# A mixture of 15 experts on blocks of routed pairs of all batches in place of every token

**Profiler page.** One profiled execution on the slowest core, in us unless ns is written; L12 is line 12 of the kernel. 1 busy time (PEld: TensorE's weight loads), 2 busy tenths in 40 slices (PEclk: granted clock), 3 DMA queues, 4 the chain that ended last, 5 costly groups with the idle time before them and its releaser, 6 DMA issues. The chain is left out here.

```text
span 2491.2 us, 25750 instructions
## 1 busy us (share of the span) xinstructions
PE 1867.3 (75%) x8310; PEld 1101.7 (44%) x8310; DVE 1113.7 (45%) x3402; ACT 700.2 (28%) x1052; POOL 554.2 (22%) x991
## 2 busy tenths in 40 slices
PE   6798899999797759666966695729999943333994
PEld 3233333333354335423542353218888842222773
DVE  3566666666455645464545554521110135552111
ACT  2466555665411321131113111402222200001220
POOL 3435445531000210031012002232222011113302
PEclk8999999999998769777977696859999965555997
DMA  5543332232020402150213123126555611112442
GB/s 157 65 63 40 40 53 40 40 53 27 23 71 27 52 28 66 23 42 28 76 24 31 34 70 37 18 68 201 188 181 187 192 40 34 34 34 96 145 129 79
DMA packets 175094, 176.65 MB, mean 71 GB/s; under 512 B 24039, under 2 KB 163180, under 8 KB 174960
## 3 DMA queue, kind: packets, MB, share of 16 engines
q1 hardware_dynamic: 163087, 157.37, 28.0%
q0 software_dynamic: 9440, 15.28, 2.4%
q10 hardware_dynamic: 2432, 2.36, 0.3%
HBM read 120.68 MB, written 15.07 MB: 54 GB/s over the span
## 5 line engine op out<-in xcount | busy, mean ns | idle before, releaser
L1865 DVE TENSOR_REDUCE ctxat_mx<-banks 128x1 f32<-128x512 f32 x512 | 333.7, 686 | 190.6 <-PE banks L1643 190.0
L1813 ACT ACTIVATE ctxat_probs<-banks 128x1024 f32<-128x1024 f32 x256 | 260.9, 1023 | 175.8 <-PE banks L1664 171.1
L1094 PE MATMUL banks<-mx_w,mx_hidden 128*128 128x256 f32 (+1 forms) x1120 | 251.2, 383 | 4.0 <-ACT mx_hidden L1107 1.2
L1082 PE MATMUL banks<-mx_xt,mx_w 128*128 128x256 f32 (+1 forms) x992 | 238.3, 399 | 9.1 <-DMA mx_b<-in_m_b 9.1
L1107 ACT ACTIVATE mx_hidden<-banks,mx_b 128x256 f32<-128x256 f32 (+1 forms) x248 | 120.8, 487 | 439.2 <-PE banks L1082 439.2
L1094 PEld LDWEIGHTS banks<-mx_w,mx_hidden 128*128 128x128 f32 (+1 forms) x1120 | 203.1, 184 | 45.8 <-ACT mx_hidden L1107 10.1
L121 PE MATMUL banks<-ident,n 128*128 128x128 f32 x160 | 39.4, 428 | 235.5 <-DVE n L112 235.5
L1082 PEld LDWEIGHTS banks<-mx_xt,mx_w 128*128 128x128 f32 x992 | 191.0, 193 | 51.6 <-issue 13.8
L1643 PE MATMUL banks<-ctxat_ks,ctxat_qs 99*128 99x512 bf16 x512 | 188.7, 387 | 30.3 <-DVE ctxat_mx L1865 25.7
L1664 PE MATMUL banks<-ctxat_qs,ctxat_ks 101*128 101x512 bf16 x512 | 154.1, 383 | 3.4 <-DMA ctxat_qs<-ctxat_mt 2.9
L1116 DVE COPY mx_xt<-banks 128x512 f32<-128x512 f32 (+1 forms) x31 | 22.5, 726 | 279.0 <-PE banks L1068 279.0
(11 more groups left out here) (428 smaller groups left out, 2870.4 us busy)
## 6 DMA issues: line engine op xcount, KB each, us to landing
mx_w<-in_m_w SPq DMA_DIRECT2D x62, 1024.0 KB, 5.1
ctxat_ks<-ctxat_kp SPq DMA_DIRECT2D x96, 128.0 KB
ctxat_qs<-ctxat_qp SPq DMA_DIRECT2D x96, 128.0 KB, 4.5
results<-mx_res SPq DMA_DIRECT2D x62, 128.0 KB, 1.7
cmix_wg<-in_gate_w SPq DMA_DIRECT2D x60, 128.0 KB, 2.2
cmix_wu<-in_up_w SPq DMA_DIRECT2D x60, 128.0 KB, 2.3
cmix_wd<-in_down_w SPq DMA_DIRECT2D x60, 128.0 KB, 2.3
at_ks<-at_kp SPq DMA_DIRECT2D x48, 128.0 KB, 6.8
```

Source lines behind the costliest of these rows:

```text
L1082: ins = nc.tensor.matmul(m.ps[:, 2 + n % 4, 0:rows], k["w1"][:, i % 2, c, f * P:(f + 1) * P], k["xt"][:, i % 2, c, :], start=(c == 0), sto ...
L1094: ins = nc.tensor.matmul(m.ps[0:tiles[t], 6 + u % 2, 0:D], k["hidden"][:, i % 2, f, starts[t]:starts[t] + tiles[t]], k["w2"][:, i % 2, f, ...
L1813: nc.scalar.activation(k["probs"][:, u % 4, :, :], m.ps[:, at:at + 2, :], ACT.Exp)\
L1865: v.tensor_reduce(k["mx"][:, g % 2, n // HG % NT, n % HG:n % HG + 1], m.ps[:, u % 2, :], AX_X, ALU.max)\
```

**Timings so far.**

- time, median of 3 runs: 2490.92 us (2490.91 to 2493.6)
- profiled execution: its time, its span: 2492.78 us, 2491.2 us
- TensorE matmul busy: 1867.3 us (75%)
- VectorE busy: 1113.7 us (45%)
- ScalarE busy: 700.2 us (28%)
- GpSimd busy: 554.2 us (22%)
- DMA: 176.65 MB, mean 71 GB/s

**Reference program.**

```python
n = layernorm(x)                                  # no gain
probs = softmax(n @ router_w + router_bias)       # 16 choices
w, e = the two largest of probs, divided by their sum
shared = (silu(conv3(n, conv_w)) * (n @ shared_up)) @ shared_down
routed = sum over both choices, where e < 15:
         w * (silu(n @ gate_w[e]) * (n @ up_w[e])) @ down_w[e]
x = x + shared + routed + (w where e == 15) * n
```

**Modification.** The four mixture stages are replaced by one routing stage for all batches, one experts stage and the return of the results. The routing stage normalises, routes, ranks the pairs of token and expert, writes the token numbers into a table in HBM that is sorted by expert, and runs the shared part. The weights of all 15 experts are loaded to the chip once, during it. The experts stage goes over 46 blocks of 128 slots of the table; each block belongs to one expert, whose number TensorE reads from a register. A block's token numbers are loaded, its rows gathered from HBM, transposed, multiplied and stored to HBM. The results are gathered by token and added to x: for batch 0 in a stage of its own, for the others during the attention of the batch before.

```diff
+BLOCK1 = P
+BLOCKS1 = (2 * TOKENS + EXPERTS1 * (BLOCK1 - 1)) // BLOCK1
...
+def experts_stage(nc, m, wg, wd, tokens, table, results):
+    RX, RO = 4, 4
...
+        @block.sync
+        def _(sp):
+            def load_ids(i):
+                slot = sp.value_load(m.block_slot1[0:1, i:i + 1], min_val=0, max_val=SLOTS1 - BLOCK1)
+                if i >= RX:
+                    sp.wait_ge(x_in[i % RX], 16 * (i // RX))
+                sp.dma_start(k["ids"][:, i % RX:i % RX + 1], table[bass.ds(slot, BLOCK1), :]).then_inc(ids_in[i % RX], 16)
+
+            def store(i):
+                sp.wait_ge(k["added"], i + 1)
+                sp.dma_start(results[i * BLOCK1:(i + 1) * BLOCK1, :], k["res"][:, i % RO, :])\
+                    .then_inc(stored[i % RO], 16)
+
+            for i in range(3):
+                load_ids(i)
+            for i in range(BLOCKS1):
+                if i + 3 < BLOCKS1:
+                    load_ids(i + 3)
+                store(i)
...
+        @block.gpsimd
+        def _(pool):
+            for i in range(BLOCKS1):
+                pool.wait_ge(ids_in[i % RX], 16 * (i // RX + 1))
+                if i >= RX:
+                    pool.wait_ge(k["turned"], i - RX + 1)
+                nc.gpsimd.indirect_dma_start(
+                    out=k["xg"][:, i % RX, :], out_offset=None, in_=tokens[:, :],
+                    in_offset=bass.IndirectOffsetOnAxis(ap=k["ids"][:, i % RX:i % RX + 1], axis=0))\
+                    .then_inc(x_in[i % RX], 16)
...
+            def turn(i):
+                pe.wait_ge(x_in[i % RX], 16 * (i // RX + 1))
+                if i >= 2:
+                    pe.wait_ge(k["xt_out"], i - 1)
+                for c in range(DC):
+                    ins = nc.tensor.transpose(m.ps[:, i % 2, c * P:(c + 1) * P], k["xg"][:, i % RX, c * P:(c + 1) * P],
+                                              m.ident[:])
+                ins.then_inc(k["turned"], 1)
+            def gate(i):
+                experts[i] = bass.ds(pe.value_load(m.block_expert1[0:1, i:i + 1], min_val=0, max_val=EXPERTS1 - 1), 1)
...
+                for c in range(DC):
+                    ins = nc.tensor.matmul(m.ps[:, BANK_GATE + i % 2, 0:2 * I1], k["xt"][:, i % 2, c, :],
+                                           one(wg[:, experts[i], c]), start=(c == 0), stop=(c == DC - 1))
+                ins.then_inc(k["gated"], 1)
+            def back(i):
+                pe.wait_ge(k["hidden"], i + 1)
...
+                nc.tensor.transpose(m.ps[:, BANK_BACK + i % 2, 0:P], k["hid"][:, i % 2, :], m.ident[:])\
+                    .then_inc(k["back"], 1)
+            def down(i):
+                pe.wait_ge(k["hid_out"], i + 1)
...
+                nc.tensor.matmul(m.ps[:, BANK_DOWN + i % 2, 0:D], k["hidt"][:, i % 2, :], one(wd[:, experts[i]]),
+                                 start=True, stop=True).then_inc(k["down"], 1)
+            turn(0)
+            turn(1)
+            gate(0)
+            turn(2)
+            gate(1)
+            back(0)
+            for i in range(BLOCKS1):
+                if i + 3 < BLOCKS1:
+                    turn(i + 3)
+                if i + 2 < BLOCKS1:
+                    gate(i + 2)
+                if i + 1 < BLOCKS1:
+                    back(i + 1)
+                down(i)
...
+        @block.vector
...
+            for i in range(BLOCKS1):
+                if i + 2 < BLOCKS1:
+                    silu(i + 2)
+                dve.wait_ge(k["down"], i + 1)
+                if i >= RO:
+                    dve.wait_ge(stored[i % RO], 16 * (i // RO))
+                v.tensor_copy(k["res"][:, i % RO, :], m.ps[:, BANK_DOWN + i % 2, 0:D]).then_inc(k["added"], 1)
...
+            mixture_route_stage(nc, m, w, tokens1, table1, experts, later)
+            experts_stage(nc, m, wg, wd, tokens1, table1, results1)
+        return_stage(nc, m, 0, results1)
         for b in range(B):
             m.x = m.xs[:, b]
-            conv_mixture_stage(nc, m, w, f"cmix{b}", a["gate_w"], a["up_w"], a["down_w"], () if b else later)
             location_stage(nc, m, f"loc2{b}", loc["l2"], b)
-            causal_attention_stage(nc, m, f"at2{b}", causal, before=pairs_before if b else None)
+            causal_attention_stage(nc, m, f"at2{b}", causal, before=pairs_before if b else None,
+                                   following=(b + 1, results1) if b + 1 < B else None)
```

More of the change, by code:

```diff
@@ L206, in causal_attention_stage @@
         "projq projk projv qfull kfull qrest krest v_out scaled qsplit ksplit fixed repk0 repk1 repq0 repq1 maxed "
-        "maxdone turned turn_out mrow scored exped masked valued o_out selected divided proj gstep ready scattered")
-    with Stage(nc, tag, sems, ATTENTION_BUFFERS, before is not None) as (block, k):
+        "maxdone turned turn_out mrow scored exped masked valued o_out selected divided proj gstep ready scattered got0 got1 got2 got3")
+    bufs = ATTENTION_BUFFERS + ((("got", [P, NT, 2, D], F32),) if following else ())
+    with Stage(nc, tag, sems, bufs, True) as (block, k):
+        here = [k[f"got{t}"] for t in range(NT)]
         qf, kf = k["ot"][:, 0:DC, :], k["ot"][:, DC:2 * DC, :]
@@ L598, in psum_logits, with ranks_of_pairs @@
     return m.ps[:, 0, 0:NT * E1].rearrange("p (t e) -> p t e", t=NT)[:, :, 0:n]
[L601 to L611, removed]
+def ranks_of_pairs(nc, m, k, bank):
+    blocks = NT + 1
+    nc.tensor.matmul(m.ps[:, bank, 0:blocks * E1], m.earlier[:], k["taken"][:].rearrange("p t e -> p (t e)"),
+                     start=True, stop=False)
+    for back in range(1, blocks):
+        ins = nc.tensor.matmul(m.ps[:, bank, back * E1:blocks * E1], m.ones[:],
+                               k["taken"][:, 0:blocks - back].rearrange("p t e -> p (t e)"),
+                               start=False, stop=(back == blocks - 1))
+    ins.then_inc(k["ranked"], 1)
@@ new lines, in mixture_route_stage, with mine @@
+def mixture_route_stage(nc, m, w, tokens, table, early, later):
+    N = B * NT
+    choices = N * 2
+    bufs = (("n", [P, B, NT, D], F32), ("nt", [P, B, DC, PAD + S], F32), ("st", [P, N, 6], F32), ("mv", [P, N, 2], F32),
+            ("rs", [P, N], F32), ("half", [P, N], F32), ("scr", [P, N], F32), ("guess", [P, N], I32),
+            ("shift", [P, N], F32), ("lg", [P, NT, E1 + 1], F32), ("ex", [P, NT, E1 + 1], F32), ("top", [P, NT, 8], F32),
+            ("idx", [P, NT, 8], U32), ("hot", [P, NT, 2, E1], F32), ("taken", [P, NT + 1, E1], BF16),
+            ("sum", [P, NT], F32), ("wt", [P, NT, 2], F32), ("own", [P, NT, 2], F32), ("place", [P, NT, E1], F32),
+            ("used", [P, E1], F32), ("base", [P, E1], F32), ("slots", [P, N, 2], F32), ("targets", [P, N, 2], I32),
+            ("experts", [P, N, 2], F32), ("th", [P, 2, S], F32), ("ga", [P, 2, S], F32), ("hid", [P, 2, S], F32),
+            ("count_i", [P, E1], I32), ("blocks", [P, E1], F32), ("upto", [P, E1, E1], F32), ("grid", [P, E1, E1], F32),
+            ("ends", [P, E1], F32), ("move", [P, E1], F32), ("number", [1, BLOCKS1, EXPERTS1], F32),
+            ("past", [1, BLOCKS1, EXPERTS1], F32), ("begin", [1, BLOCKS1, EXPERTS1], F32), ("first", [1, BLOCKS1], F32),
+            ("expert", [1, BLOCKS1], F32), ("slot", [1, BLOCKS1], F32), ("column", [P, choices, E1], F32),
+            ("chosen", [P, choices, E1], F32), ("moved", [P, choices], F32))
+    sems = ("step gstep made stated rooted applied turned nt_out routed logits rexp picked ranked slotted scattered gated "
+            "tanhed hidden down added padded copied early later")
+    BANK_LOGITS, BANK_RANKS, BANK_GATE, BANK_UP, BANK_DOWN = 2, 3, 4, 5, 6
+    order = Order()
+    for n, step in enumerate(
[3 rows of a table added]
+            "add3 rows0".split()):
+        order.put(n, step[:-1], int(step[-1]))
+    order.close()
+    STEPS, upto = order.steps, order.upto
+    def mine(b):
+        return slice(b * NT, (b + 1) * NT)
+    with Stage(nc, "cmix", sems, bufs, True) as (block, k):
@@ L612, in _ @@
         @block.sync
         def _(sp):
[L614 to L622, removed]
+            for dst, src in early:
+                sp.dma_start(dst, src).then_inc(k["early"], 16)
@@ L623, in _ @@
+            for kind, b, _ in STEPS:
+                if kind == "apply":
+                    sp.wait_ge(k["applied"], b + 1)
+                    sp.dma_start(batch_rows(tokens, b), k["n"][:, b]).then_inc(k["copied"], 16)
+                    for dst, src in later[b::B]:
                         sp.dma_start(dst, src).then_inc(k["later"], 16)
-            if later:
-                sp.wait_ge(k["later"], 16 * len(later))
+            sp.wait_ge(k["copied"], 16 * B)
+            if early:
+                sp.wait_ge(k["early"], 16 * len(early))
@@ L627, in _ @@
+            sp.wait_ge(k["later"], 16 * len(later))
         @block.tensor
         def _(pe):
[L629 to L648, removed]
+            for kind, b, _ in STEPS:
+                if kind == "turn":
+                    pe.wait_ge(k["applied"], b + 1)
+                    if b:
```

(221 more changed lines are left out.)

168 lines of the change are left out of this document (145 added, 23 removed), and 3 rows, old and new, of the table order.

**Forecast.** The removed mixture stages were taken as TensorE-bound, the new experts blocks as each paying the whole way through loads, engines and store. 2491 - 424 + 95 + 460 + 26 = 2648 us, range 2565 to 2720 us.

**Effect.** Run time went up by 6.3%.

The kernel with the change took 2648.25 us, the median of 4 runs (2645.35 to 2650.94), against 2492.06 us (2490.91 to 2493.6) for the kernel before. The ratio is 1.0626 with a 95% interval of 1.0608 to 1.0645: it became slower by 156 us.

What follows compares the result with a forecast made beforehand.

Steps and rivals of the forecast that it cites:

- the return: Return of results: 16 us for batch 0, about 10 us in the attention of the others; 26 us in the sum.
- The routing stage: Convolution, shared projection, logits and transposes of all batches: 17 us of TensorE a batch, about 95 us with start and scatters.
- The experts stage: 46 blocks of 128 pairs, each paying the whole way from store to copy: 10.0 us a block, 460 us.
- The four mixture stages removed: Second layer's mixture stage, once per batch, 105.7 us and 105.3 us for the last: about 424 us removed.
- the stretch on TensorE: Experts stage, each block: transpose, the register's load, two matmuls, transpose and last matmul, estimated at 2.8 us.
- The arithmetic alone: Experts stage: three matmuls and three transposes, under 2 us a block, some 85 us in all.
- The two landings: Experts stage, each block: the numbers landing 2.4 us and the gather 3.1 us.
- The way from a finished addition over the store to the next load: Experts stage, each block: from a finished addition over the store to the next issue, 1.2 us.
- The way to end faster: Experts stage: landings overlap with engines' work, 4 us a block, experts 184 us, kernel 2372 us; chance of faster 0.10.

**Why the prediction was right.**

The prediction gave 2648 us with 2565 to 2720 us, and the kernel took 2648.25 us. The direction and the mechanism were right. That the middle was hit to a microsecond is luck: the experts stage took 12.7 us more than priced and began later by 3.8 us, the return took some 11 us less, the routing stage 1.8 us less, and from the last routed tokens to the end the kernel took 4 us less (861.1 us, before 865.2 us).

The main cause of the slowdown is that the experts stage works as a ring over single blocks. The numbers of a block's tokens are loaded only after the store of the block four earlier; TensorE and ScalarE put the newly gathered block ahead of the work that leads to the next store, and VectorE the products of a newer block. So all blocks but the first four pay the whole latency of two DMAs and of the engines in turn, 10.5 us in the round read from the trace and 10.8 us as a mean, where a block takes 2.1 us in the middle of the stage once the ring is open. With the numbers loaded seven blocks ahead, and nothing else changed but the buffers and semaphores for it, the stage fell from 472.7 to 110.0 us and the kernel to 2285.7 us, 8.2% below the kernel before. With one block more of lead the kernel took 2421.7 us, 5.4 us a block: two blocks share the latency.

Point by point:

- The four mixture stages removed were priced at 424 us from their own rows (105.7 and 105.3 us for the first and the last). This held: what replaced them took 579.7 us, and the span grew by 156.5 us.
- The routing stage was priced at 95 us, from 17 us of TensorE a batch. It took 93.2 us, with TensorE busy for 62 us, 15.5 us a batch.
- The experts stage was priced at 460 us, 46 blocks of 10.0 us. It took 472.7 us: not 46 rounds but 42 of 10.76 us, and 21 us for the start and the end. The mis-sized term in it is the stretch on TensorE, from the transposes to the copy: 2.8 us were estimated from matmuls of a busy stage, and it took 4.0 us, since TensorE stood idle for 6.5 us ahead of each block and the mean granted clock of the stage was 0.59; at seven blocks of lead, at a clock of 1.00, it took 2.1 us. The arithmetic alone, put at 85 us, kept TensorE busy for 87.8 us once the ring was open and for 168.9 us in it. The two landings were priced a little too high, 2.4 and 3.1 us for 2.2 and 2.7 us in the round read from the trace. They were medians of a stage that also moves 1 MB weight matrices and loads the numbers from GpSimd's queue, not SyncE's; which of these counts was not tested.
- The way from a finished addition over the store to the next load was put at 1.2 us from another stage with the same steps. It took 1.1 us.
- The return was priced at 16 us for batch 0 and 10 us in the attention of the others. The first took 13.8 us. The others cost 5 us at most: from the first load of an attention to the store of its routed tokens, the three batches whose attention now carries a return took 299.6 us before and 304.6 us after, the fourth, which carries none, 100.2 and 96.1 us; all four 399.8 and 400.7 us.
- A start that came 3.8 us later (the mixture began at 681.2 us, before at 677.4 us) wasn't in the sum.
- The way to end faster that the prediction named, landings that overlap with the engines' work for 4 us a block and 2372 us, is what the order of the program excluded. Two loads under way at once gave 2421.7 us, and enough of them 2285.7 us.

One thing the prediction hadn't seen is how many orders close the ring. It named SyncE's and TensorE's. Moving TensorE's transpose behind the last matmul gave only 89.7 us (2558.5 us); with ScalarE's copy of the new rows moved behind its older work as well, the kernel took 2436.1 us, SyncE's order unchanged. Freeing one engine's order was not enough while another still met the newest block first. (ScalarE's order was not moved alone.)

The Trainium skill, "DMA: Bandwidth & Descriptors", section "Anatomy of one DMA", gives about 2.0 us of a DMA that GpSimd issues as fixed, whatever it carries, and the bytes at 436 GB/s on top of it. By the Trainium skill's sum a gather of 128 rows (128 KB) would take an estimated 2.3 us. The trace has 2.8 us as a median and 2.6 us at the least. The other two DMAs of a block go out on SyncE's queue, for which that section gives no sum: the numbers, 512 bytes, took 2.0 us to land as a median, and the store of 128 KB 1.7 us, so in this trace the size hardly counts there either. From this one would expect that a smaller block hardly shortens the round, since its two landings hardly shrink with it; that was not run.

**What to carry to other kernels.**

Where blocks go through a chain of small DMAs, follow one buffer around: from its release over the load, the gather and each engine's place in its own order to the next release, and divide that way by the number of blocks that can be on it at once. Here a ring of four buffers was worth nothing in the steady state, since the load of the newest was issued after the store of the oldest and the engines took newer blocks first. Busy shares don't show it: less work took longer. The mend that needed no new order was a few more blocks of lead, which here cost eight buffers for numbers and rows in place of four (4 KB more in each partition), eight more semaphores, and a loop's bound.

**What the runs showed of the hardware.**

The wait lengthened the work. At seven blocks of lead the same 414 matmul records of TensorE were busy for 87.8 us at a granted clock of 0.93, where with the change as it is, in its ring, they were busy for 168.9 us at 0.59. The four records of a gate took 2.07 us after an idle time of 6.5 us and 1.03 us with TensorE hardly idle, which is the ratio of the two levels of its clock, 1.2 and 2.4 GHz. So about 81 us of TensorE's busy time in the ring came with the lower clock, not from more work.

From a finished copy to the next load of numbers SyncE needs 1.1 us. The store's issue ends at 936.44 and the next load is issued at 937.17, 0.73 us later, with nothing to wait for: the gather that frees the load's buffer had landed long before. The trace has five small instructions there, which fetch the block's place in the table into a register, check it and work out the address: the register load takes 0.27 us (median of 46) and the four others 0.15, 0.02, 0.04 and 0.03 us, 0.5 us together; the rest lies between them. The Trainium skill, "DMA: Bandwidth & Descriptors", section "Latency and other measured facts", gives a floor of about 600 ns for such a register load (`tensor_load`). The trace doesn't agree: the load itself took less than half of that, and only the whole gap is longer.
